# A four-layer attention and feed-forward kernel: the second routed layer in one buffer, with other queues for its stores and another order of its sums

### Which function is being tuned?

```python
x = x + _L0_xattn_ref(...)
x = x + _L0_ffn_ref(...)                 # routed: 8 experts, 1 chosen
x = x + _L1_xattn_ref(...)
x = x + _L1_ffn_ref(_layernorm(x), ...)  # routed: 16 experts, 3 chosen; "layer 3" of the kernel
x = x + _L2_xattn_ref(...)               # "layer 4" of the kernel
x = x + _L2_ffn_ref(...)
x = x + _L3_xattn_ref(...)
x = x + _L3_ffn_ref(...)

def _L1_ffn_ref(x, gate, W1, b1, W2, b2):
    raw_gate = jax.nn.softmax(jnp.einsum('btd,de->bte', x, gate), axis=-1)
    _, topk_idx = jax.lax.top_k(raw_gate, TOP_K)                  # TOP_K = 3
    ...
    gate_topk = gate_topk / jnp.maximum(jnp.sum(jnp.abs(gate_topk), axis=-1, keepdims=True), EPS)
    hidden = jax.nn.relu(jnp.einsum('btd,edh->bteh', x, W1) + b1)
    expert_out = jnp.einsum('bteh,ehd->bted', hidden, W2) + b2
    return jnp.einsum('bte,bted->btd', gate_topk, expert_out)
```

### What does the change do?

Layer 3 scatters its tokens into the buffer that its tiles are stored to, and each tile is stored where it was loaded from. GpSimd waits, ahead of the scatters, until that buffer has been cleared; the sixteen tail clears of layer 3 are taken out. Layer 3 lists 16 slots from three batches, where it listed 8, and the list's later steps move to slots 3, 4, 6 and 8. GpSimd stores slots 12 to 31, where it stored 11, 13, 15, 17, 19 and 21. Batch 0's gathers wait for the stores up to slot 30, where it was slot 26. Batch 1's sums move from the tile loop to the first tiles of layer 4, and batch 0's power of the variance (the reciprocal root of the layer norm) moves from batch 2's gathers to batch 1's. The semaphores of scatters and gathers are split.

```diff
-PRIOR = {1: (11, 15, 19, 23), 3: (27, 39, 51, 63)}
-SHARE = range(11, 23, 2)
-EARLY = {1: 4, 3: 8}
+PRIOR = {1: (11, 15, 19, 23), 3: (31, 39, 51, 63)}
+SHARE = range(12, 32)
+UNDER_WAY = {1: 2, 3: 2}
+EARLY = {1: 4, 3: 16}
-FROM = {1: 3, 3: 4}
+FROM = {1: 3, 3: 8}
-LISTED = {1: (1, 2), 3: (1, 2)}
-TURNED = {1: 0, 3: 0}
-LATE = (0, 4, 8)
+LISTED = {1: (1, 2), 3: (3, 6)}
+TURNED = {1: 0, 3: 4}
+LATE = (1, 4, 8)
...
+        rows_of = {1: rowbuf, 3: outbuf}
...
                     elif s == EARLY[l]:
-                        for row in zero_rows(l):
-                            zero_tail(l, row)
+                        if l == 1:
+                            for row in zero_rows():
+                                zero_tail(row)
+                            sp.wait_ge(s_zero, 16 * E)
                         sp.wait_ge(s_es, list_no(l) + 2)
...
                         scattered(l, 3)
-                        sp.wait_ge(s_zero[l], 16 * E)
...
-                        tile_load(at, s)
+                        tile_load(l, at, s)
...
-            def tile_store(s):
+            def tile_stores(first, last):
 
                 pool.wait_ge(s_es, list_no(3) + 2)
-                _, values = nc.values_load_multi_w_load_instructions(at_list[3][0:1, s:s + 1], ...
+                _, values = nc.values_load_multi_w_load_instructions(at_list[3][0:1, first:last], ...
-                if s == SHARE[0]:
-                    pool.wait_ge(s_clr[3], 16 * 8)
-                pool.wait_ge(s_yb, tile_before[3] + s + 1)
-                nc.gpsimd.dma_start(outbuf[bass.ds(values[0] * P, P)], tile_of(ys, s % PLACES)).then_inc(s_yp[s % PLACES], 16)
+                for s in range(first, last):
+                    pool.wait_ge(s_yb, tile_before[3] + s + 1)
+                    nc.gpsimd.dma_start(outbuf[bass.ds(values[s - first] * P, P)], tile_of(ys, s % PLACES)).then_inc(s_yp[s % PLACES], 16)
...
+            for i in range(UNDER_WAY[1]):
+                pool.wait_ge(*gathered(1, last_of(1, 3) - i))
+            pool.wait_ge(s_clr[3], 16 * 8)
+            pool.wait_ge(s_past, loads["s_past"])
             for b in range(B):
                 scatter(3, b, (0, 1))
...
-            for s in SHARE:
-                tile_store(s)
+            for s in SHARE[::10]:
+                tile_stores(s, s + 10)
             gather(3, 0)
-            gather(3, 1)
-            gather(3, 2, 0, 3)
+            gather(3, 1, 0, 8)
             power(16)
-            gather(3, 2, 3, 8)
+            gather(3, 1, 8)
+            gather(3, 2, 0, 4)
             power(17)
-            gather(3, 2, 8)
+            gather(3, 2, 4)
...
+                if l == 4 and t == -1:
+                    add_experts(3, 1, (0, 1))
+                if l == 4 and t == 0:
+                    add_experts(3, 1, (2,))
+                    stats_of(norm_no(4, 1), 1)
...
-                    if l == 3 and s in (NS - 4, NS - 2):
-                        add_experts(3, 1, ((s + 4 - NS) // 2,))
                 for s in range(NS - LAG, NS):
                     add_bias(s, experts[s])
-                if l == 3:
-                    add_experts(3, 1, (2,))
-                    stats_of(norm_no(4, 1), 1)
```

More of the change, by code:

```diff
@@ L165, in build @@
         lens = sb("lens", KINDS * SLOT_TILES[3], parts=16)
-        zero_at = {l: sb(f"zero_at{l}", 16, parts=1, dt=I32) for l in MOE}
+        zero_at = sb("zero_at", MOE[1][0], parts=1, dt=I32)
         reach = {l: sb(f"reach{l}", segs[l] + 2) for l in MOE}
@@ L289, in build @@
         s_gd = sem("s_gd")
-        s_zero = {l: sem(f"s_zero{l}") for l in MOE}
+        s_zero = sem("s_zero")
         s_past = sem("s_past")
@@ L299, in build @@
         s_b2l = sem("s_b2l")
-        s_rows = [sem("s_rows0"), sem("s_rows1")]
-        s_sc1 = [sem(f"s_sc1_{b}") for b in range(B)]
+        s_gat = [sem(f"s_gat{i}") for i in range(max(UNDER_WAY.values()))]
+        s_yp = [sem(f"s_yp{r}") for r in range(PLACES)]
+        s_scat = [sem(f"s_scat{b}") for b in range(B)]
         s_xs = [sem(f"s_xs{r}") for r in range(PLACES)]
@@ L310, in build @@
         s_ys = [sem(f"s_ys{r}") for r in range(PLACES)]
-        s_yp = {r: sem(f"s_yp{r}") for r in range(1, PLACES, 2)}
         s_gad = sem("s_gad")
@@ L379, in build, with placed, gathered, last_of @@
         tile_before = {1: 0, 3: SLOT_TILES[1]}
[L380 to L389, removed]
+        def placed(n):
+            return s_scat[n % 2], 16 * (W + n // 2 + 1)
+        def gathered(l, n):
+            k = UNDER_WAY[l]
+            done = len(range(n % k, T * TOPK[1], UNDER_WAY[1])) if l == 3 and n % k < UNDER_WAY[1] else 0
+            return s_gat[n % k], 16 * (done + n // k + 1)
+        def last_of(l, b):
+            return (b + 1) * W * TOPK[l] - 1
         def norm_no(l, b):
@@ L464, in _ @@
                 first, count = MOE[l][0] * REGION * P, SLOT_TILES[l] - T * TOPK[l]
-                load(s_past, rowbuf[first:first + count * P].rearrange("(p r) f -> p r f", p=P),
+                load(s_past, rows_of[l][first:first + count * P].rearrange("(p r) f -> p r f", p=P),
                      zero[:, 0:P].unsqueeze(1).to_broadcast([P, count, P]))
@@ L518, in _, with zero_rows, zero_tail @@
             expert_biases(1)
[L520 to L524, removed]
+            def zero_rows():
+                sp.wait_ge(s_za, 1)
+                _, values = nc.values_load_multi_w_load_instructions(zero_at[0:1, :], engines=(mybir.EngineType.SP,), min_val=0, max_val=(NR - 1) * P,
                                                                      skip_runtime_bounds_check_because="a region is a tile longer than the rows that it can hold")
                 return values
-            def zero_tail(l, at):
-                sp.dma_start(rowbuf[bass.ds(at, P)], zero[:, 0:P]).then_inc(s_zero[l], 16)
+            def zero_tail(at):
+                sp.dma_start(rowbuf[bass.ds(at, P)], zero[:, 0:P]).then_inc(s_zero, 16)
             def tiles_of(l, first, last):
@@ L539, in scattered, with tile_load @@
                     for i in range(b + 1):
-                        sp.wait_ge(s_sc1[i], 16 * W)
+                        sp.wait_ge(s_scat[i], 16 * W)
                 else:
                     for i in (1, 0):
-                        sp.wait_ge(*rows_landed(last_of(SCATTERS, 3, b) - i))
-            def tile_load(at, s):
-                sp.dma_start(tile_of(xs, s % PLACES), rowbuf[bass.ds(at[s] * P, P)]).then_inc(s_xs[s % PLACES], 16)
+                        sp.wait_ge(*placed(last_of(3, b) - i))
+            def tile_load(l, at, s):
+                sp.dma_start(tile_of(xs, s % PLACES), rows_of[l][bass.ds(at[s] * P, P)]).then_inc(s_xs[s % PLACES], 16)
             def tile_store(at, s):
@@ L554, in _ @@
                 if l == 3:
-                    for i in (1, 0):
-                        sp.wait_ge(*rows_landed(last_of(GATHERS, 1, 3) - i))
+                    for i in range(UNDER_WAY[1]):
+                        sp.wait_ge(*gathered(1, last_of(1, 3) - i))
                     expert_weights(3)
@@ L578, in _ @@
                             sp.wait_ge(s_xt, tb + s - PLACES + 1)
-                        tile_load(at, s)
+                        tile_load(l, at, s)
                     if s >= PLACES:
-                        if s == PLACES:
-                            sp.wait_ge(s_clr[l], loads[s_clr[l].name])
+                        if l == 1 and s == PLACES:
+                            sp.wait_ge(s_clr[1], loads[s_clr[1].name])
                         if l == 1 or not own_store(s - PLACES):
@@ L629, in power @@
                 nc.gpsimd.tensor_tensor(nmr[:, at], nmr[:, at], rstd[:, at], ALU.mult).then_inc(s_rstd, 1)
-            def last_but_one_landed(i):
-                if i >= 2:
-                    pool.wait_ge(*rows_landed(i - 2))
             def scatter(l, b, parts=range(W)):
@@ L642, in scatter @@
                         t = b * W + w
-                        if l == 3:
-                            last_but_one_landed(SCATTERS[3] + t * TOPK[3] + k)
-                        placed = nc.gpsimd.indirect_dma_start(rowbuf[0:MOE[l][0] * REGION * P], bass.IndirectOffsetOnAxis(slots[:, k * T + t:k * T + t + 1], 0), tile_of(xn_all, t), None)
+                        n = t * TOPK[l] + k
+                        if l == 3 and n >= 2:
+                            pool.wait_ge(*placed(n - 2))
+                        i = nc.gpsimd.indirect_dma_start(rows_of[l][0:MOE[l][0] * REGION * P], bass.IndirectOffsetOnAxis(slots[:, k * T + t:k * T + t + 1], 0), tile_of(xn_all, t), None)
                         if l == 1:
-                            placed.then_inc(s_sc1[b], 16)
+                            i.then_inc(s_scat[b], 16)
                         else:
-                            placed.then_inc(s_rows[(SCATTERS[3] + t * TOPK[3] + k) % 2], 16)
-            def tile_store(s):
+                            i.then_inc(s_scat[n % 2], 16)
+            def tile_stores(first, last):
```

(24 more changed lines are left out.)

### What did one profiled run look like?

The page is one execution under the profiler, slowest core; times in us unless marked ns, Lnnn a source line. Parts: engine busy times, 40 slices in busy tenths (PEclk is TensorE's granted clock), DMA queues, the critical chain, the costliest instruction groups (busy, mean ns, idle before and its releaser), DMA issues.

```text
span 538.3 us, 10062 instructions
## 1 busy us (share of the span) xinstructions
PE 415.3 (77%) x2628; PEld 344.9 (64%) x2628; DVE 336.5 (63%) x1143; ACT 240.1 (45%) x635; POOL 221.6 (41%) x276
## 2 busy tenths in 40 slices
PE   5887869999899888667899927763999999963450
PEld 5866758887676787357889915543767857752340
DVE  6656545654777767223444526667747588768887
ACT  1332316555344531444667713542566565742321
POOL 3511760035413777750215567554212254451215
PEclk9697559999798967577999968978999999995555
DMA  7999646892190111242336522110000000000002
GB/s 199 306 406 407 148 142 211 290 318 80 43 378 20 45 40 45 73 129 83 115 108 164 152 57 68 40 34 6 1 2 0 1 2 1 1 1 1 0 1 78
DMA packets 64421, 56.48 MB, mean 105 GB/s; under 512 B 12178, under 2 KB 50542, under 8 KB 64238
## 3 DMA queue, kind: packets, MB, share of 16 engines
q1 hardware_dynamic: 57534, 45.61, 25.9%
q0 software_dynamic: 4288, 8.79, 5.2%
q10 hardware_dynamic: 2544, 1.44, 0.9%
HBM read 24.10 MB, written 31.72 MB: 104 GB/s over the span
## 4 chain that ended last, share of the span: by engine, by line
PE 30%; DMA 18%; DVE 18%; POOL 13%; issue 10%; ACT 5%; DVEq 4%; SPq 1%; POOLq 0%; ACTq 0%
POOL rowbuf L645 8%; DMA vZ<-outbuf,slots 5%; PE bank L2104 4%; DMA rowbuf<-h_sb,slots 4%; PE bank L2250 4%; PE bank L2263 4%; DMA h_sb<-outbuf,slots 3%; PE bank L2120 3%; PE bank L2109 2%; POOL rstd L622 2%; PE bank L1959 2%; DMA wall<-outbuf,slots 2%; ACT xn L1631 2%; DVE stats L825 1%; DVE x L1285 1%
## 5 line engine op out<-in xcount | busy, mean ns | idle before, releaser
L1725 ACT ACTIVATE r<-bank,b 128x128 f32<-128x128 f32 x218 | 66.3, 366 | 36.1 <-PE bank L2250 35.3
L622 POOL TENSOR_TENSOR rstd<-veps,mhalf 128x4 f32<-128x4 f32 x32 | 33.8, 1057 | 110.4 <-DVE veps L830 110.1
L2263 PE MATMUL bank<-wall,r 128*128 x436 | 69.5, 293 | 11.9 <-DVE h_sb L1298 10.9
L645 POOL DMA_INDIRECT rowbuf<-h_sb,slots x64 | 63.0, 985 | 34.0 <-DMA rowbuf<-h_sb,slots 15.5
L2263 PEld LDWEIGHTS bank<-wall,r 128*128 128x128 f32 x436 | 59.1, 202 | 14.6 <-issue 12.8
L672 POOL DMA_INDIRECT vZ<-outbuf,slots x40 | 38.7, 968 | 60.5 <-DMA outbuf<-h_sb 35.8
L2250 PE MATMUL bank<-on,e_sb 128*128 128x128 f32 x348 | 58.4, 300 | 0.0
L2120 PE MATMUL bank<-vB,eT 128*128 128x36 f32 x384 | 50.8, 282 | 0.0
L2120 PEld LDWEIGHTS bank<-vB,eT 128*128 128x128 f32 x384 | 50.8, 206 | 0.0
L2250 PEld LDWEIGHTS bank<-on,e_sb 128*128 128x128 f32 x348 | 49.7, 210 | 0.1
L1298 DVE TENSOR_TENSOR h_sb<-bank,b2all 128x128 f32<-128x128 f32 x86 | 24.8, 290 | 38.0 <-PE bank L2263 36.4
(11 more groups left out here) (304 smaller groups left out, 840.1 us busy)
## 6 DMA issues: line engine op xcount, KB each, us to landing
outbuf<-zero SPq DMA_DIRECT2D x17, 1024.0 KB, 13.3
wall<-in_w SPq DMA_DIRECT2D x4, 2048.0 KB, 12.3
h_sb<-rowbuf SPq DMA_DIRECT2D x86, 64.0 KB, 2.1
outbuf<-h_sb SPq DMA_DIRECT2D x80, 64.0 KB, 2.1
rowbuf<-zero SPq DMA_DIRECT2D x24, 64.0 KB, 1.5
x<-in_x ACTq DMA_DIRECT2D x4, 256.0 KB, 5.6
rowbuf<-h_sb,slots POOLq DMA_INDIRECT x64, 2.2
b2all<-in_L_ffn_b SPq DMA_DIRECT2D x1, 1024.0 KB, 13.8
```

What stands on the lines that cost most here:

```text
L622: r = nc.gpsimd.tensor_tensor(rstd[:, at], veps[:, at], mhalf[:, 0:W], ALU.pow)
L645: placed = nc.gpsimd.indirect_dma_start(rowbuf[0:MOE[l][0] * REGION * P], bass.IndirectOffsetOnAxis(slots[:, k * T + t:k * T + t + 1], 0), ...
L1725: i = a.activation(hT[:, u * 512 + c * P:u * 512 + (c + 1) * P], bank[2 + u][:, c * P:(c + 1) * P], ACT.Relu, bias=b1[l][:, bass.ds(e * C ...
L2263: y = mm(bank[6 + s % 2][:, 0:P], hT[:, (s % 2) * 512 + c * P:(s % 2) * 512 + (c + 1) * P], wall[:, bass.ds(e * n + (WHALF + c * P), P)], ...
```

### How long did it take before?

| | before |
|---|---|
| time, median of 3 | 539.93 us |
| profiled execution: own time, span | 540.01 us, 538.3 us |
| PE, PEld | 415.3 us (77%), 344.9 us (64%) |
| DVE | 336.5 us (63%) |
| ACT | 240.1 us (45%) |
| POOL | 221.6 us (41%) |
| chain of waits: PE, DMA, DVE, POOL, issue | 30%, 18%, 18%, 13%, 10% |
| load of a tile, issue to landing, median | 2.1 us |
| store of a tile, issue to landing, median | 2.1 us |

### What did the forecast say?

The routed layer's tile loop and the gathers behind it were taken as the bound. Gathers 10.4 us earlier, less 2 us given back, made 8.4 us: 539.9 - 8.4 = 531.5 us, range 525 to 536.5.

### Did it help?

The edit saved 1.6% of the run time.

The changed kernel takes 531.17 us (median of four runs, 530.57 to 534.10) against 540.12 us of the kernel before on the same chip (median of four; the 539.93 us given earlier are of three of them). The ratio is 0.984, with a 95% interval of 0.980 to 0.988: 8.95 us faster. The experiments ran in two later sessions, in which the kernel before took 537.66 us (the first four) and 537.36 us (the last two) and the changed kernel was not run again, so they are compared with it by their ratios. Two of the ten executions of the first experiment were in a slower state; its median counts them and its ratio doesn't. The profiled execution of the changed kernel is the slowest of its four, 534.1 us with a span of 532.4 us, so its trace shows only 5.9 us of the gain; where the other 3 us went in it is told at the end.

The account below looks back on a forecast made before the run.

Parts of the forecast that it names:

- no longer stands still at tile 8: Layer 3's tile loop: with sixteen early tiles and no tails, tile 8 follows at about 237, slot 31 12 us earlier.
- The restart at half clock: TensorE at tile 8, after 8.23 us of standing: the restart at half clock goes too; no size of its own.
- The wait taken out of the loop: VectorE's 10.09 us wait for batch 1's gathers leaves the tile loop, but layer 4 still needs the gathers.
- GpSimd's prompt stores: Ahead of batch 0's gathers: prompt stores from GpSimd bring the first gather to near 270.3, 10.4 us earlier.
- Only the gathers' shift gets through: Tile loop into layer 4: the loop ends some 22 us sooner, but only the gathers' 10.4 us reach the time.
- The 2 us given back: Ahead of layer 4: batch 1's power waits for sums and TensorE idles and restarts at half clock, costing 2 us.
- The way to the other side: GpSimd's twenty stores each keep the engine until landed, 42 instead of 24 us: about 547 us; chance of slower 0.06.

Follow-up runs that it names:

- the first experiment: The changed kernel with layer 3's early list back to 8 slots and its steps as before: 539.61 us against 537.66 of the kernel before, ratio 1.003.

### Why was the prediction right, and what in it was not?

The prediction was 531.5 us, 525 to 536.5; the kernel took 531.17.

**The main cause** is the tile loop of the second routed layer, which no longer stands still at tile 8. Before, tile 8's load waited for SyncE's sixteen clears (9.68 us of issuing) and for the last scatter, and TensorE idled for 8.23 us. The list now names 16 tiles from three batches and no clears are issued, so tile 8 is transposed at 237.61 instead of 245.54 (the prediction said about 237), slot 31 is done at 268.99 instead of 280.49 (predicted 268.5), and the first gather leaves at 271.42 instead of 280.73 (predicted 270.3). It takes both halves. With the early list alone put back to 8 tiles the kernel took 539.6 us, no faster than the one before (ratio 1.003, 0.998 to 1.007); with the clears alone put back 543.0 us, slower (1.012, 1.007 to 1.017); with the 16-tile list alone in the old kernel 539.1 us (0.999, 0.995 to 1.003). In the same three runs slot 31 was done at 278.07, 279.02 and 277.93, only 1.5 to 2.6 us earlier than in the kernel before; with both halves it is 11.5 us.

The traces show why. In the kernel before the clears were issued by 239.5 us and the last scatter at 241.29, and tile 8's load left at 243.72: by these times the scatter ended last, and with the clears gone and 8 early tiles a wait of 5.78 us was left. With 16 early tiles the clears come later in SyncE's program: in the old kernel they were issued from 242.07 to 250.5, when all scatters had been issued, and slot 16's load left at 252.79. Now it is the clears that end last, and TensorE waits 7.76 us there. Without them that load left at 244.04, while eight more tiles were at hand. Not run was the kernel before without its clears and with its own stores.

**The restart at half clock** was said to go as well. It did: from 243 to 255 us the granted clock rose from 0.72 to 1.00 of 2.4 GHz. By the Trainium skill's "TensorE: Matmul & The Clock Gate" (Part 1, "What's actually happening") the default state is throttled and activity releases it. The trace agrees: 0.48 us for the transpose right behind the 8.23 us of idling, 0.30 us for the same transpose in the running loop. What the restart cost by itself was not measured apart from the wait.

**The wait taken out of the loop** (10.09 us of VectorE, for batch 1's gathers) was said to be worth nothing by itself, since layer 4 needs the gathers anyway. The runs agree within their noise: with the sums put back in the loop VectorE waited 11.18 us and the kernel took 532.1 us, 0.988 of the kernel before (0.984 to 0.992), which can't be told from the change's 0.984 (0.980 to 0.988).

**GpSimd's prompt stores** stood in the sum as what brings the first gather to 270.3. The figure was near, the credit wrong. With the stores shared as before and batch 0's gathers behind slot 26 again, the first gather left at 267.70, 3.7 us earlier than with the change's 20 stores, and the kernel took 530.9 us (0.987, 0.981 to 0.993). This part of the change is worth nothing that can be measured. With SyncE's stores slot 26's bias was added at 262.46 and the first gather left 5.2 us later, but slot 30's bias came only at 267.18, so waiting for four tiles more costs as much or more.

**"Only the gathers' shift gets through"** gave the right size for a reason that was too simple. The gathers' shift (9.3 us at the first, 9.7 at the last) is what the time shows (8.95). The tile loop itself ended 24.8 us sooner (22 were forecast), and none of the other 15 us got through. But the gathers aren't the sole limit. With three under way instead of two they left every 1.25 us and the kernel was no faster (531.8 us; 0.988, 0.983 to 0.994): GpSimd runs in order, the next gathers stand behind a power of the norm that waits for VectorE's sums, and these waits grew from 6.2 to 13.8 us. Nor are the powers' waits by themselves: with the sums back in the tile loop and the powers in their old order they were 2.4 us, and with two gathers under way first to last still took 81.3 us. So the traces point to the loop of gathers, sums and powers as a whole, which is argued and not shown; the old order with three gathers under way, which should take out both waits, was not run.

**The 2 us given back**, for a power that would wait for sums and for TensorE idling and restarting at half clock ahead of layer 4, were mis-sized: 10.4 us were expected at the first gather and 8.4 at the end; it was 9.3 and 8.95. Waits for powers between the gathers did grow, to 6.2 us from 0.21 + 0.46 + 2.10 = 2.8, but the gathers themselves took less, so that first to last came out even (82.0 against 82.3 us). TensorE did run at a lower clock there, 0.72 of 2.4 GHz from 330 to 360 us against 0.89 in the kernel before, and the last gather was none the later for it. The first gather gained 1.1 us less than forecast and 1.6 us less were given back, so the two misses nearly cancel. That the forecast came within 0.4 us of the time is luck.

**The way to the other side**, stores that keep GpSimd until they land, didn't happen: each held it for 0.54 to 0.60 us while its data took a median 2.1 us to land.

### What carries over to other kernels?

When a producer and a consumer overlap, look for the first consumer that waits for the last producer, and for whatever the issuing queue must do just ahead of it. Letting more consumers start early paid here only once that housekeeping went too: either half alone gave nothing that could be measured, both together 9 us, because the load waits for the scatters and for the clears, and only the later of the two counts. And a long wait inside a loop (10 us here) was worth nothing that could be measured, since what follows the loop needs the same data.

### What did the runs show of the hardware?

TensorE's clock came back after very different times of steady work. In the changed kernel's profiled execution TensorE idled for 5.89 us, started again at 367.76 and was busy without a gap; two stretches of it:

```profile
374.00:376.00 2.00, 2.00 (x8) 1.38 (x8) 1.05 (x2) 0.12 (x1) 0.00 (x0) 0.50 0.03 8
376.00:378.00 2.00, 2.00 (x16) 1.86 (x15) 1.55 (x4) 1.41 (x3) 0.00 (x0) 0.89 0.00 0
```

In the kernel with the stores shared as before, the same work began at 365.45, after 8.68 us of idling:

```profile
366.00:368.00 2.00, 2.00 (x5) 0.92 (x4) 1.00 (x3) 0.69 (x1) 1.94 (x3) 0.50 0.00 0
368.00:370.00 2.00, 2.00 (x15) 1.70 (x14) 1.38 (x2) 1.20 (x3) 0.20 (x1) 0.93 0.00 0
```

The clock stayed at 1.2 GHz for over 8 us in the one and for under 3 us in the other. From batch 3's power to the next but one took 18.06 us in the one (364.46 to 382.52) and 15.21 us in the other (362.16 to 377.37); it took 15.29 us in the kernel before. At batch 3's power the changed kernel's trace is 8.7 us ahead of the kernel before's, two powers later 5.9 us, and 5.9 us at the end. This is the 3 us by which its profiled execution falls short of the medians.

The eight traces of this case fall into two groups. The same stretch took 15.2 to 16.0 us in five of them, with the clock back at 2.4 GHz within 5 us of TensorE's restart, and 18.0 to 18.3 us in three, where it stayed at 1.2 GHz for over 8 us: the changed kernel, the kernel before with the 16-tile list (17.98 us) and the changed kernel with three gathers under way (18.34 us). It suggests, without showing it, why executions of one kernel differ by 3 to 6 us (528.33 to 534.92 with three gathers). What decides it was not found. A comparison of two single traces can be off by these 3 us.

A plain 64 KB store landed in a median 2.1 us from GpSimd's queue (20 stores of the changed kernel), and in a median 2.1 us from SyncE's over the whole of the kernel before (80 stores). In one stretch of the kernel before, 165 to 335 us, SyncE's 57 stores landed in a median 1.9 us and GpSimd's six in 2.1 us. The Trainium skill's "DMA: Bandwidth & Descriptors" (Specifications) gives a first-byte latency of about 1 us on GpSimd's path and 0.6 us on SyncE's. The stretch agrees in the direction, with 0.2 us between the medians of whole transfers; no run here measures a first byte.
